# Three weight buffers, experts by tile count, results by ScalarE's queue, and weights in seven pieces with one piece in flight

### What does this kernel compute?

```python
x = x + xattn(layernorm(x), ctx_1024, Wq, bq, Wk, bk)        # (4, 1024, 1024)
xt = layernorm(x).reshape(4096, 1024)
scores = sigmoid(xt @ gate_w.T)
_, sel = top_k(scores + expert_bias, 2)
# rows sorted by expert, each scaled by its score
routed_in = xt[tok_idx] * scores_sorted[:, None]
h = silu(ragged_dot(routed_in, w1t, group_sizes))             # hidden 704, 8 experts, bf16
h = h * ragged_dot(routed_in, w3t, group_sizes)
routed_out = ragged_dot(h, w2t, group_sizes)
shared = silu(xt @ sw1.T) * (xt @ sw3.T) @ sw2.T               # float32
out = x + shared.at[tok_idx].add(routed_out)
```

### What does the change do?

The routed stage gets three weight buffers. The plan ranks the experts by tile count, largest first, and its table holds for each tile its expert's turn and the place of its buffer, which TensorE takes as an offset. The first expert's seven pieces (four up, three down) are issued together as soon as the first gathers have landed; for later experts GpSimd waits for each piece to land before it issues the next. The plan is made one item earlier, and so are the last scatters and the first gathers. ScalarE's queue stores the results. Since the third buffer lies where the closing stage keeps its blocks of hidden values, the first three tiles of these are loaded to another place during the routed stage, and the rest, and all of x, after the last routed tile.

```diff
+        apart = (q - a0) // 2
+        every = at("we", [P, 2 * (apart // 2) + up + down + 16], BF16, a0)
+        bufs = [every[:, k * (apart // 2):k * (apart // 2) + up + down] for k in range(EBUF)]
+        self.w_up = [t[:, 0:up].rearrange("p (c n) -> p c n", n=2 * HID) for t in bufs]
+        self.w_down = [t[:, up:up + down].rearrange("p (c n) -> p c n", n=D) for t in bufs]
+        self.we = every
+        self.apart = apart // 2
         rt = region("rt", w + 24576, 20480)
...
-                dispatched[b, j + 2 if b == 0 else j // 2 if b == NB - 1 else j] += (JT * b + j,)
+                at = (b, j + 2) if b == 0 else (b, j) if b < NB - 1 else (b - 1, ITEMS - 1) if j < 2 else (b, 0)
+                dispatched[at] += (JT * b + j,)
+
+        def units(t):
+
+            if t < JT:
+                return m.h0[t % 3][:]
+            return m.hb[t // JT % 2][:, :, (t % JT) * P:(t % JT + 1) * P]
...
-                    if b == NB - 1 and p == 2:
+                    if b == NB - 1 and p == 0:
+                        eng.wait_ge(s.v_plan, PLAN_ROWS)
+                        for e in range(E):
+                            row = eng.value_load(m.rows_i[0:1, 1, e:e + 1], min_val=e * REG, max_val=e * REG + TOK)
+                            eng.dma_start(rows_d[bass.ds(row, P), :], m.zeros[:]).then_inc(s.d_tail, 16)
+                    if b == NB - 1 and p == 1:
                         first_rows()
                     store_h(n)
...
+            def load_h0(t):
+                if t >= 3:
+                    eng.wait_ge(s.v_hl, 2 * (t - 2))
+                eng.dma_start(m.h0[t % 3][:], h_d[0][:, :, t * P:(t + 1) * P]).then_inc(s.d_h0[t % 3], 16)
 
             for t in range(ET):
                 if t + GD < ET:
                     load_g(t + GD)
-                if t >= 1:
-                    store_y(t - 1)
                 if t == 3:
+                    for k in range(3):
+                        eng.wait_ge(s.d_h[k], stored(NB * ITEMS - 3 + k))
                     for c in range(HC):
                         eng.dma_start(m.wd_raw[:, c], sw2[c]).then_inc(s.d_wd, 16)
-                if t == 30:
+                if t == 40:
                     eng.wait_ge(s.v_wd, HC + 1)
-                    for b in (0, 1):
-                        for k in range(3):
-                            eng.wait_ge(s.d_h[k], stored(NB * ITEMS - 3 + k))
-                        eng.dma_start(m.hb[b][:], h_d[b]).then_inc(s.d_hb[b], 16)
-                    for n in (0, 1):
-                        eng.dma_start(m.xd[n][:], x1_d[n]).then_inc(s.d_xd[n], 16)
-            store_y(ET - 1)
-
+                    for n in range(3):
+                        load_h0(n)
...
-            for t in (2, 3):
+            load_h0(3)
+            for t in range(4):
                 load_xd(t)
+            load_hb(1)
+            load_hb(2)
             for t in range(NT):
-                if t % JT == JT - 1 and 2 <= t // JT + 2 < NB:
+                if t % JT == JT - 1 and JT <= t and t // JT + 2 < NB:
                     load_hb(t // JT + 2)
...
-            def load_up(e):
-                for cs in (slice(0, DC // 2), slice(DC // 2, DC)):
-                    eng.dma_start(m.we_u[:, e % 2, cs, :], w13[e][:, cs, :]).then_inc(s.d_wup[e % 2], 16)
-
-            def load_down(e):
-                eng.dma_start(m.we_d[:, e % 2], w2[e]).then_inc(s.d_wdn[e % 2], 16)
+
+
+            def load_up(k, e):
+                buf = (k + 2) % EBUF
+                for n in range(DC // 2):
+                    cs = slice(2 * n, 2 * n + 2)
+                    eng.dma_start(m.w_up[buf][:, cs, :],
+                                  w13[bass.ds(e, 1)][:, :, cs, :].rearrange("o p c n -> p (o c) n")).then_inc(
+                                      s.d_wup[buf], 16)
+                    if k >= 1:
+                        eng.wait_ge(s.d_wup[buf], 16 * (DC // 2 * (k // EBUF) + n + 1))
+
+            def load_down(k, e):
+                buf = (k + 2) % EBUF
+                for n in range(HC // 2):
+                    cs = slice(2 * n, 2 * n + 2)
+                    eng.dma_start(m.w_down[buf][:, cs, :],
+                                  w2[bass.ds(e, 1)][:, :, cs, :].rearrange("o p c n -> p (o c) n")).then_inc(
+                                      s.d_wdn[buf], 16)
+                    if k >= 1:
+                        eng.wait_ge(s.d_wdn[buf], 16 * (HC // 2 * (k // EBUF) + n + 1))
+
+            def expert_of(k):
+                return eng.value_load(m.order[0:1, k:k + 1], min_val=0, max_val=E - 1)
...
+            for p in (0, 1):
+                eng.memset(m.rh[p][:, HID:HC * P], 0.0).then_inc(s.c_pad, 1)
             for t in range(GD):
                 eng.wait_ge(s.d_g[t], 16)
-            eng.wait_ge(s.p_up, ITEMS * (NB - 1) + 2)
-            load_up(0)
-            eng.wait_ge(s.p_up, ITEMS * (NB - 1) + 3)
-            load_down(0)
-            eng.wait_ge(s.p_up, ITEMS * (NB - 1) + 5)
-            load_up(1)
-            load_down(1)
-            for p in (0, 1):
-                eng.memset(m.rh[p][:, HID:HC * P], 0.0).then_inc(s.c_pad, 1)
             eng.wait_ge(s.v_plan, PLAN)
-            for e in range(E):
-                if e >= 2:
-                    last = eng.value_load(m.ends[0:1, e - 2:e - 1], min_val=1, max_val=ET)
+            eng.wait_ge(s.p_up, ITEMS * (NB - 1))
+            for k in range(E):
+                if k >= EBUF:
+                    last = eng.value_load(m.ends[0:1, k - EBUF:k - EBUF + 1], min_val=1, max_val=ET)
+                e = expert_of(k)
+                if k >= EBUF:
                     eng.wait_ge(s.p_ru, last)
                     eng.sem_inc(s.g_turn, 1)
-                    load_up(e)
+                elif k >= 1:
+                    eng.wait_ge(s.p_ru, 2)
+                load_up(k, e)
+                if k == 0:
+                    load_down(k, e)
+                    eng.wait_ge(s.d_wup[2], 16 * DC // 2)
+                    eng.sem_inc(s.g_w, 1)
+                    eng.wait_ge(s.d_wdn[2], 16 * HC // 2)
+                    eng.sem_inc(s.g_w, 1)
+                    continue
+                eng.sem_inc(s.g_w, 1)
+                if k >= EBUF:
                     eng.wait_ge(s.p_dn, last)
                     eng.sem_inc(s.g_turn, 1)
-                    load_down(e)
-                eng.wait_ge(s.d_wup[e % 2], 32 * (e // 2 + 1))
-                eng.sem_inc(s.g_w, 1)
-                eng.wait_ge(s.d_wdn[e % 2], 16 * (e // 2 + 1))
+                load_down(k, e)
                 eng.sem_inc(s.g_w, 1)
...
+            def store_y(t):
+                eng.wait_ge(s.a_y, t + 1)
+                eng.wait_ge(s.v_y, t + 1)
+                eng.dma_start(y_d[t * P:(t + 1) * P, :], m.y[t % 2][:]).then_inc(s.d_y[t % 2], 16)
+
...
                 if t >= 1:
                     y_left(t - 1)
+                    store_y(t - 1)
...
-                expert = eng.value_load(m.table[0:1, 1, t:t + 1], min_val=0, max_val=E - 1)
-                return expert & 1, expert * 2 + 1, expert * 2 + 2
-
-            def routed_up(t, buf, up_loaded):
+                both = eng.value_load(m.table[0:1, 1, t:t + 1], min_val=0, max_val=(EBUF - 1) * m.apart * E + E - 1)
...
-                        ins = eng.matmul(to, m.gt[t % GR][:, c, :], m.we_u[:, buf, c, first:first + cols],
+                        ins = eng.matmul(to, m.gt[t % GR][:, c, :], m.we[:, bass.ds(place + (c * 2 * HID + first), cols)],
...
-                                         m.we_d[:, buf, c, i * 512:(i + 1) * 512], start=c == 0, stop=c == HC - 1)
+                                         m.we[:, bass.ds(place + (DC * 2 * HID + c * D + i * 512), 512)], start=c == 0, stop=c == HC - 1)
...
+                mark(eng.scalar_tensor_tensor(m.key[:], m.tiles[:], float(E), m.index8[:], ALU.mult, ALU.subtract))
+                mark(eng.tensor_tensor(m.larger[:], m.key[:].unsqueeze(1).broadcast_to([P, E, E]),
+                                       m.key[:].unsqueeze(2).broadcast_to([P, E, E]), ALU.is_gt))
+                mark(eng.tensor_reduce(m.rank9[:, 0:E], m.larger[:], AX, ALU.add))
...
+                    if b == NB - 2 and p == 5:
+                        plan()
```

More of the change, by code:

```diff
@@ L36 @@
 DMA_RING = 8192
-KEEP = 7072
+KEEP = 7392
 GROUP = 512
@@ L48 @@
 AHEAD = 8
+EBUF = 3
 def nth(n, ring):
@@ L99, in __init__ @@
         self.p_cnt, self.v_plan, self.d_tail, self.v_slot = one("p_cnt"), one("v_plan"), one("d_tail"), one("v_slot")
-        self.d_wup, self.d_wdn, self.g_w = ring("d_wup", 2), ring("d_wdn", 2), one("g_w")
+        self.d_wup, self.d_wdn, self.g_w = ring("d_wup", EBUF), ring("d_wdn", EBUF), one("g_w")
         self.d_g = ring("d_g", GR)
@@ L106, in __init__ @@
         self.c_pad, self.g_turn = one("c_pad"), one("g_turn")
+        self.d_h0 = ring("d_h0_", 3)
         self.d_wd, self.a_wd, self.v_wd = one("d_wd"), one("a_wd"), one("v_wd")
@@ L148, in __init__ @@
```

(126 more changed lines are left out.)

11 lines of the change are left out of this document (removed).

### Where does the old version spend its time?

One profiled execution on the slowest core, in us unless ns is written; L12 is line 12 of the kernel. 1 busy time (PEld: TensorE's weight loads), 2 busy tenths in 40 slices (PEclk: granted clock), 3 DMA queues, 4 the chain that ended last, 5 costly groups with the idle time before them and its releaser, 6 DMA issues.

```text
span 1882.9 us, 25728 instructions
## 1 busy us (share of the span) xinstructions
PE 1818.2 (97%) x8763; PEld 1316.1 (70%) x8823; DVE 783.1 (42%) x1346; ACT 539.3 (29%) x742; POOL 198.5 (11%) x310
## 2 busy tenths in 40 slices
PE   8799999999999999999999799999999969999999
PEld 6588888888877778777878455555555535688887
DVE  5666666657633222222222123333222213366665
ACT  5544444444424333232322012211111112111110
POOL 0001111011101110110111000000000000122221
PEclk9899999999999999999999899999999979999999
DMA  6436554547635343334325962658249682377673
GB/s 236 169 122 204 179 159 161 165 147 233 212 108 165 122 149 112 111 130 140 112 90 174 214 166 68 145 125 219 73 109 189 146 179 57 98 255 273 247 262 145
DMA packets 195622, 299.82 MB, mean 159 GB/s; under 512 B 86064, under 2 KB 125104, under 8 KB 191408
## 3 DMA queue, kind: packets, MB, share of 16 engines
q1 hardware_dynamic: 180368, 223.72, 37.8%
q0 software_dynamic: 15136, 74.46, 15.1%
HBM read 207.69 MB, written 107.48 MB: 167 GB/s over the span
## 4 chain that ended last, share of the span: by engine, by line
PE 91%; DMA 3%; issue 2%; DVE 1%; ACT 1%; SPq 1%; POOL 0%; POOLq 0%; ACTq 0%; DVEq 0%
PE ps_a L1424 13%; PE ps_c L1495 12%; PE ps_b L1424 10%; PE ps_b L1507 9%; PE ps_a L1362 9%; PE ps_b L1362 9%; PE ps_a L1546 7%; PE ps_c L1546 7%; PE ps_a L1495 6%; PE ps_d L1336 3%; DMA we<-in_w 3%; PE ps_c L1330 2%; PE ps_d L1519 1%; PE ps_a L1304 1%; PE ps_c L1437 1%
## 5 line engine op out<-in xcount | busy, mean ns | idle before, releaser
L1495 PE MATMUL ps_c<-we,rt_gt 128*128 x1123 | 309.2, 356 | 32.6 <-POOLq L664 29.6
L1424 PE MATMUL ps_a<-xt,wu 128*128 128x512 f32 x1152 | 266.1, 390 | 0.0
L1424 PEld LDWEIGHTS ps_a<-xt,wu 128*128 128x128 f32 x1152 | 215.6, 188 | 44.7
L1424 PE MATMUL ps_b<-xt,wu 128*128 128x512 f32 x960 | 224.1, 392 | 0.0
L1495 PE MATMUL ps_a<-we,rt_gt 128*128 x545 | 208.8, 383 | 0.0
L1424 PEld LDWEIGHTS ps_b<-xt,wu 128*128 128x128 f32 x960 | 180.7, 189 | 38.3
L1495 PEld LDWEIGHTS ps_c<-we,rt_gt 128*128 128x128 bf16 x1136 | 111.9, 99 | 125.9 <-issue 35.8
L1507 PE MATMUL ps_b<-we,rt_ht 128*128 x828 | 194.2, 379 | 2.3 <-DVE rt_ht L1219 1.1
L862 ACT ACTIVATE rl_sil<-ps_c 128x192 f32<-128x192 f32 (+1 forms) x142 | 58.1, 461 | 339.0 <-PE ps_a L1495 339.0
L1228 DVE TENSOR_TENSOR rt_rh<-rl_sil,ps_c 128x192 bf16<-128x192 f32 x71 | 25.1, 354 | 310.2 <-ACT rl_sil L862 310.2
L1507 PEld LDWEIGHTS ps_b<-we,rt_ht 128*128 128x128 bf16 x852 | 83.4, 98 | 97.8 <-issue 1.9
(11 more groups left out here) (190 smaller groups left out, 2457.7 us busy)
## 6 DMA issues: line engine op xcount, KB each, us to landing
we<-in_w POOLq DMA_DIRECT2D x16, 1408.0 KB, 16.4
y_d<-rl_y SPq DMA_DIRECT2D x71, 256.0 KB, 2.2
rows_xraw<-in_xt SPq DMA_DIRECT2D x32, 512.0 KB, 4.6
rows_xr<-in_x SPq DMA_DIRECT2D x32, 512.0 KB, 3.6
x_d<-rows_xr SPq DMA_DIRECT2D x32, 512.0 KB, 3.5
xt_d<-rows_x2t SPq DMA_DIRECT2D x32, 512.0 KB, 3.6
hid_xo<-x_d SPq DMA_DIRECT2D x32, 512.0 KB, 4.8
last_st<-xt_d SPq DMA_DIRECT2D x56, 256.0 KB, 4.0
```

The costliest lines, as they stand in the source:

```text
L1424: ins = eng.matmul(bank[:, i], m.wu[k][:, hw, c, :], xb[:, hx, c, :], start=first and c == 0, stop=last and c == DC - 1)
L1495: ins = eng.matmul(to, m.gt[t % GR][:, c, :], m.we_u[:, buf, c, first:first + cols], start=c == 0, stop=c == DC - 1)
```

### How long did it take before?

| | before |
|---|---|
| time, median of 3 | 1884.4 us |
| profiled execution | 1884.62 us, span 1882.9 us |
| TensorE matmul busy | 1818.2 us (97%) |
| VectorE / ScalarE / GpSimd busy | 783.1 / 539.3 / 198.5 us |
| hidden products end | about 1046.4 us |
| routed tiles | 1058.0 to 1631.8 us |
| closing stage on TensorE | 1631.8 to 1878.5 us |
| granted clock, 1040 to 1060 us and 1520 to 1540 us | 0.76 and 0.54 |
| granted clock, 1080 to 1500 us | 1.00 |

### Faster or slower?

The kernel now needs 1.2% less time.

The changed kernel takes 1861.38 us (median of four runs, 1858.79 to 1862.09) against 1884.1 us before: the ratio is 0.988, with a 95% interval of 0.9868 to 0.9892. The profiled execution has a span of 1859.9 us against 1882.9.

The account below looks back on a forecast made before the run. TensorE was taken to set the end from the first routed tile on, idling notably only in two waits for expert weights. Removing 14.3 and 21.3 us gave 1884.4 - 35.6 + 0.7 = 1849.5 us, range 1842 to 1859.

Parts of the forecast that it names:

- what bounds the routed stage: From the first routed tile TensorE sets the end, idling notably only twice, on expert weights; otherwise a tile costs 7.68 us.
- both waits go: TensorE's 11.62 and 17.97 us waits for expert weights vanish; with slow restarts this removes 14.3 and 21.3 us.
- the start: First routed tile: weights issued near 1029, landing by 1042 to 1046, and 12.5 us to its down product; removes 14.3 us.
- the rest of the routed stage: After the first tile's down product: the second weight wait and its slow restart go, removing 21.3 us.
- the order by tile count: Second wait: three buffers and falling tile counts give each load at least 54 us against about 40 us for serial pieces.
- The step that failed: Closing stage: blocks load after the last tile, 5.6 MB taking 22 us against need at 27; 0 to 4 us lost.
- the stores' new queue: Result stores move from SyncE to ScalarE, busy a fifth of the time; no certain cost on the path.
- the address arithmetic: TensorE's weight address, a register plus a constant in 36 matmuls per tile, might cost a sequencer operation it can't hide.
- the slower case of the forecast: Weight addresses cost TensorE 0.04 us per matmul, 102 us over 71 tiles, so about 1951 us; slower was given 0.04.

### Why the direction was right and the size wrong

**Main cause.** The kernel is 22.7 us faster because TensorE no longer waits 11.62 and 17.97 us for expert weights: the first wait is 1.62 us, the second is gone. With the slow restarts the stretch up to the last routed tile became 11.5 + 19.6 = 31.1 us shorter in the traces; the closing stage then gave 8.1 us back.

**Right: what bounds the routed stage, and that both waits go.** 35.6 us were forecast for the two waits for weights, 31.1 came. The 1861.4 us are 11.9 above the forecast of 1849.5: by the traces some 7.4 from the closing stage, 2.8 from the start and 1.7 from the rest of the routed stage. With the order kept and each load gated as with two buffers, one piece in flight, TensorE waited 25.2 us and the kernel took 1892.3 us. A third buffer with experts in their old order and up to four pieces in flight took 1860.5 us, as fast as the change. So the early start that the third buffer gives is enough to remove the second wait. Whether it is needed stays open: two buffers with the experts in order and several pieces in flight were not run, and an estimate from the measured landings leaves them a wait of only some 1 to 5 us. That the first one went because its load was issued at 1029.1 instead of 1039.9 us, after the earlier gathers, is read from the traces and was not run alone.

**Right in outcome, wrong in its share: the order by tile count.** The forecast gave the end of the second wait to buffers and order together. The order only repairs what the serial pieces break: with one piece in flight and the old order the kernel took 1883.0 us, nothing gained over before; with four in flight the old order is as good. An expert one piece at a time was put at 40 us, against at least 54 us of tiles; the second expert's pieces took about 55 us (1062.6 to 1118), those of the last turn about 47, so the cover was thinner than it looked.

**Mis-sized: the start.** 14.3 us were forecast and 11.5 came: the up weights landed 1.62 us after they could be used, and the first tile took 13.9 us to its down product instead of the 12.5 estimated, with the granted clock at 0.91 of full over 1040 to 1060 us, that is, part of the time at the 1.2 GHz level and not at 2.4. Of the seven profiled executions with the new start, five show 0.91 or 0.92 over these 20 us and two show 1.00, and in these two the tile took 12.2 us: the estimate was sound and the slow level is what it left out.

**Mis-sized, slightly: the rest of the routed stage.** 21.3 us were forecast and 19.6 came. No wait for weights is left there; the other 1.7 us are single tiles of 7.74 us and more, so that a tile took 7.71 us on average instead of 7.69. What lengthens them is not shown.

**The step that failed: the closing stage.** The prediction asked when the block of hidden values would arrive for the fifth tile, added 0 to 4 us for it, and entered 0.7 in the sum; 8.1 us were lost. The block itself was not late: VectorE split its values at 1624.20 us without waiting. The prediction should have asked what 5.6 MB issued at once do to the small transfers that come next: the last result store, and behind it the first gather of routed rows. With two banks of sums these are due for the third tile, 2 x 7.71 = 15.4 us in. Before, the first addition began 8.2 us after the last cast; after the change, 16.1 us: the last store took 3.86 us instead of 2.1, the gathers 7.2 in the median instead of 3.7. TensorE waited 5.80 us and restarted slowly, 8.1 us in all. This is what puts 1861.4 above the range that was given, 1842 to 1859. Holding the big loads back until the first gather was in gave 1856.9 us, moving only the result stores back to SyncE's queue 1856.8, and both together, with the block loaded ahead of x, 1852.3. In the trace of the last, 6.8 of the 8.1 us are back; the rest of its gain is mostly the first tile, which there ran at the full clock. The forecast of 1849.5 would then have been 2.8 us off.

**Wrong too: the stores' new queue, put at nothing.** They were taken to be free because ScalarE is idle most of the time. It is not ScalarE's time that they cost: the last store is on the chain that ended last, and it landed in 2.08 us in both runs with the stores on SyncE's queue, and in 3.73 to 4.59 us in the five with them on ScalarE's. Putting the stores back alone took the kernel from 1861.4 to 1856.8 us, of which 3.2 us lie behind the last cast. The Trainium skill, page "DMA: Bandwidth & Descriptors", section "Queues, rings and completion order", says that SyncE and ScalarE each own one ring on each of the same 16 engines, that an engine takes turns between the rings that have work, packet by packet, and that within a ring descriptors are consumed in order. By that rule a store issued on SyncE's queue ahead of the closing loads goes first, and one on ScalarE's queue shares with them. The times of the last store agree with it, but do not show that the ring is the reason: with the store on SyncE's queue the first closing load also left 0.4 us behind it (1599.62 us), and in the changed kernel the loads began 0.8 us ahead of it (1600.72 against 1601.51). In the routed stage the median landing was 4.1 us on ScalarE's queue and 2.7 on SyncE's, but with up to four weight pieces in flight it was 2.7 on ScalarE's queue as well.

**Right to rate low: the address arithmetic.** The plain tile costs 7.68 us before and after, and the average rose by 0.024 us, so the slower case of the forecast, 0.04 us for each of 36 matmuls of a tile (1.4 us), did not happen.

### What carries over to other kernels?

When a buffer takes over space that a later stage preloaded into, look beyond the late load itself: here the cost was in the small dependent transfers that now shared the engines with a burst. Find the first consumer that needs a freed bank, and issue the bulk after what that consumer waits for. Serial pieces stretch a load (29 us against 20 for the same up weights) and were not gentler on the result stores (4.1 us in the median against 2.7), so count the shortest stretch of work that has to cover them. Before sorting work to hide a load, try letting the load go faster: here both gave the same time.

### What did the runs show that I had not expected?

The first up weights came no sooner with half the bytes behind them. After, four pieces of up weights and three of down (4.4 MB) were issued from 1029.1 us and TensorE started at 1047.9, 18.8 us later. Before, the weights of two experts (8.8 MB) were issued from 1039.9 and TensorE started at 1058.0, 18.1 us later.

A stretch of TensorE at the 1.2 GHz level came even behind a wait of 1.62 us: matmul pairs took 0.95 us instead of 0.54 from about 1056.7 to 1059.8 us, inside the first tile, after the short idle times of its chain (1.62, 1.63 and 0.61 us). The page "TensorE: Matmul & The Clock Gate" of the Trainium skill, section "What's actually happening", says that the clock follows how busy the array has lately been. The traces agree in that one long wait is not needed; and the same short waits do not always bring the slow level (0.91 here, 1.00 in two other profiled executions).
